# Two-layer attention block on eight cores: all four head groups of a self-attention batch turned by VectorE and DMA instead of two by TensorE, with V copied by ScalarE and a re-timed schedule

## The chip, the cores and the metric

One Trainium2 chip, 8 cores, one program on all of them, no exchange between cores: each core takes 8 of the 64 batch entries. The metric is the device time of the slowest core in microseconds (us). Each core has TensorE (PE in the rows, its weight loads PEld), VectorE (DVE), ScalarE (ACT), GpSimd (POOL) and SyncE (SP), which here only issues DMAs.

## The reference

Two layers, each with the same three blocks, on x of shape (64, 128, 128) and a context of shape (64, 77, 96), all float32:

```python
x = attn(ln(x, g1, b1), ln(x, g1, b1), Wq1, Wk1, Wv1, Wo1, bo1) + x   # self: 128 keys
x = attn(ln(x, g2, b2), context,       Wq2, Wk2, Wv2, Wo2, bo2) + x   # cross: 77 keys
h, gate = split(ln(x, g3, b3) @ Wff1 + bff1)
x = h * gelu(gate) @ Wff2 + bff2 + x
# attn: q = x Wq, k = c Wk, v = c Wv in 16 heads of 64; softmax(q k / 8) v, heads side by side, @ Wo + bo
```

## The kernel before, in words

A core holds its 8 batch entries in SBUF (128 tokens on the partitions, 128 channels free). For each head the product of Wq and Wk is made once per layer (items "p", tiles a_hi and a_lo); items "w" multiply it with the keys (w_hi, w_lo); a **unit** is four heads of one batch entry, so a batch entry has four units q = 0 to 3 (`UPB`), an attention has 32 (`UNITS`) and a layer 64. Nearly all products are made of three matmuls of rounded halves (`three`: hi x hi, lo x hi, hi x lo).

The program is written as **steps** S, one unit starting at each. Every engine walks through the same steps in its own order and waits on counting semaphores. For unit k, started at step k:

- step k: TensorE makes the scores (`make_scores`, tile sc_ps, two banks), VectorE takes the negative maximum (nmax, L1006)
- step k+1 (`EXP_LAG`): ScalarE makes the four exponentials with their sums (L864), VectorE the reciprocal (L1037), GpSimd scales the probabilities (L574)
- the probabilities must be turned (keys onto the partitions). Units q = 0 and 1 (`BY_SQUARES = 2`): at step k+2 (`SQUARES_LAG`) VectorE turns 32 x 32 squares inside the partitions (L984, STREAM_TRANSPOSE, into sq), then SP stores them to a DRAM buffer (L450, turns<-sq) and fetches them back in the order of the squares (L460, pt_sq<-turns, four DMAs of 64 KB for a self-attention unit, three for a cross one). Units q = 2 and 3: at step k+3 (`T_LAG`) TensorE turns four 128 x 128 blocks (L722, tr_ps) and ScalarE copies them (L875, pt)
- step 4b+7 (`PV_LAG = 4` after unit q = 3 of batch entry b): `weigh_values` (L745, ot_ps) in two halves of eight heads: half 0 uses units 0 and 1, half 1 units 2 and 3. ScalarE copies half 0 and VectorE half 1 (L400, ot)
- one step later (`Y_LAG = 5`) `project` (L757) in two halves; in self-attention both at one step, in cross-attention half 1 a step later (`in_two_steps`); then VectorE adds the residual (L956)

So, with b the batch entry whose scores are being made and i = S mod 4: the last unit of entry b-1 is made at i = 3, and its values are weighed at i = 3 of the next four steps.

Into these steps `Plan` puts the **items**: "w" by the tables `SELF_W_AT` and `CROSS_W_AT`, "v" (values of a batch entry, two halves, v_sb, copied by VectorE, L923), "p", "x" (normalised rows turned), "a" (feed-forward). The first item of a step goes right behind the scores, the others at its end (`plan.rest`). All items share three PSUM banks (it_ps) in a ring; `item_out` counts their copies and TensorE waits for it before it uses a bank again.

SP is a queue in order: weights of the next attention or layer are loaded between the stores and fetches; while SP waits for a store to land, nothing behind it is issued. The table of steps: 0 to 31 self, 32 to 63 cross, 64 to 73 the end of the feed-forward, with the next layer's opening in it (`PERIOD = 73`).

## Time and profile before

| | us |
|---|---|
| median of 3 runs | 421.0 (418.27 to 421.71) |
| the profiled execution, whole time | 418.58 |
| its span, slowest core (core 2) | 416.6 |
| spans of cores 0 to 7 | 415.2, 413.4, 416.6, 414.7, 413.4, 414.5, 415.1, 414.9 |
| TensorE busy, core 2 | 406.1 (97%) |
| VectorE, ScalarE, GpSimd busy | 328.6, 316.0, 171.2 |
| mean granted TensorE clock | 1.000 on every core, 0.996 on core 2 |

The profile is of one execution, on the slowest core unless said otherwise. A busy TensorE is one with a matmul in flight; matmuls overlap, so the distance from start to start is the price of one, not its duration.

### The profile page before, as it was taken

What the parts mean: (1) busy time and instruction counts of PE and PEld (TensorE: products, weight loads), DVE (VectorE), ACT (ScalarE), POOL (GpSimd) and SP (SyncE); (2) the same over time, 40 slices, a digit from 0 to 9 for tenths busy, and PEclk for the clock granted to TensorE, in tenths of its full rate; (3) what the DMA queues carried; (4) which work ended last, traced back from release to release, by engine and by line L of the source; (5) the groups of instructions that cost most, each with busy time, mean ns of one, the idle gap of its engine ahead of it and who ended that gap; (6) DMA issues with size and microseconds to landing.
All of it is one profiled execution on the core that took longest, in us unless ns stands there. A gap on an engine that the chain in (4) does not pass through costs nothing.

```text
span 416.6 us, 10571 instructions; the slowest of 8 cores (413.4 to 416.6 us)
## 1 busy us (share of the span) xinstructions
PE 406.1 (97%) x3446; PEld 366.0 (88%) x3446; DVE 328.6 (79%) x812; ACT 316.0 (76%) x1311; POOL 171.2 (41%) x220
## 2 busy tenths in 40 slices
PE   8899999999999999989999999999999999999997
PEld 8788988888899998878988899898889999888897
DVE  3999898797879877854779988888977798787654
ACT  3697978777888888875367978788887888878722
POOL 2456564442333764421203447443433235635220
PEclk9999999999999999999999999999999999999999
DMA  8945323324442234533120432321343222223201
GB/s 207 256 131 144 77 90 89 86 76 115 118 133 76 62 87 114 153 92 76 52 88 27 142 101 77 103 84 64 98 116 99 72 71 90 85 85 93 69 3 50
DMA packets 45237, 40.13 MB, mean 96 GB/s; under 512 B 6080, under 2 KB 38336, under 8 KB 45184
## 3 DMA queue, kind: packets, MB, share of 16 engines
q1 hardware_dynamic: 45184, 39.46, 33.0%
q8 instruction: 28, 0.46, 0.5%
q14 instruction: 25, 0.20, 0.2%
HBM read 24.24 MB, written 15.20 MB: 95 GB/s over the span
## 4 chain that ended last, share of the span: by engine, by line
PE 85%; DVE 6%; DMA 3%; ACT 2%; issue 2%; SPq 1%; DVEq 0%
PE ot_ps L757 13%; PE ot_ps L745 13%; PE it_ps L587 10%; PE it_ps L589 9%; PE it_ps L588 9%; PE sc_ps L587 7%; PE tr_ps L722 6%; PE sc_ps L588 6%; PE sc_ps L589 6%; DMA x<-in_x 2%; DVE w_lo L914 2%; PE it_ps L645 1%; PE tr_ps L772 1%; DMA turns<-sq 1%; PE it_ps L607 1%
## 5 line engine op out<-in xcount | busy, mean ns | idle before, releaser
L574 POOL TENSOR_TENSOR probs<-probs,rrec 128x308 f32<-128x308 f32 (+1 forms) x128 | 111.4, 871 | 184.9 <-DVE rrec L1037 183.1
L864 ACT ACTIVATE probs<-sc_ps,nmax 128x128 f32<-128x128 f32 (+1 forms) x512 | 171.4, 358 | 10.5 <-DVE nmax L1006 10.2
L864 ACT ACTIVATION_READ_ACCUMULATOR probs<-sc_ps,nmax 128x1 f32 x512 | 110.5, 216 | 0.0
L914 DVE TENSOR_TENSOR w_lo<-it_ps,w_hi 128x312 fp32r<-128x312 f32 (+1 forms) x128 | 73.1, 577 | 22.5 <-ACT w_hi L838 21.8
L838 ACT CAST w_hi<-it_ps 128x312 fp32r<-128x312 f32 (+1 forms) x128 | 64.7, 512 | 30.0 <-PE it_ps L589 27.0
L1006 DVE TENSOR_REDUCE nmax<-sc_ps 128x4 f32<-128x308 f32 (+1 forms) x128 | 73.2, 572 | 4.4 <-PE sc_ps L589 4.1
L757 PEld LDWEIGHTS ot_ps<-wo_sb,ot 128*128 128x128 f32 x512 | 63.0, 192 | 2.3
L757 PE MATMUL ot_ps<-wo_sb,ot 128*128 128x128 f32 x512 | 64.9, 275 | 0.0
L587 PE MATMUL sc_ps<-w_hi,xt_hi 128*128 128x312 f32 (+1 forms) x128 | 51.4, 401 | 0.0
L923 DVE COPY v_sb<-it_ps 128x512 f32<-128x512 f32 (+1 forms) x64 | 42.8, 672 | 5.5 <-PE it_ps L589 5.3
L875 ACT COPY pt<-tr_ps 128x512 f32<-128x512 f32 (+1 forms) x64 | 37.9, 592 | 11.6 <-PE tr_ps L722 11.3
L588 PE MATMUL sc_ps<-w_lo,xt_hi 128*128 128x312 f32 (+1 forms) x128 | 45.1, 352 | 0.0
L589 PE MATMUL sc_ps<-w_hi,xt_lo 128*128 128x312 f32 (+1 forms) x128 | 44.9, 351 | 0.0
L984 DVE STREAM_TRANSPOSE sq<-probs 128x512 f32<-128x512 f32 (+1 forms) x64 | 40.8, 637 | 2.8 <-POOL probs L574 2.7
L587 PE MATMUL it_ps<-xt_hi,a_hi 128*128 128x256 f32 x128 | 37.5, 293 | 3.2 <-DVE xt_lo L947 2.4
L722 PE MATMUL tr_ps<-ident,probs 128*128 128x128 f32 (+1 forms) x256 | 38.5, 272 | 0.0
L745 PE MATMUL ot_ps<-pt_sq,v_sb 128*64 128x128 f32 (+1 forms) x512 | 35.0, 279 | 1.7 <-DMA pt_sq<-turns 1.6
L589 PE MATMUL it_ps<-xt_hi,a_lo 128*128 128x256 f32 x128 | 36.0, 281 | 0.0
L588 PE MATMUL it_ps<-xt_lo,a_hi 128*128 128x256 f32 x128 | 36.0, 281 | 0.0
L722 PEld LDWEIGHTS tr_ps<-ident,probs 128*128 128x128 f32 (+1 forms) x256 | 31.6, 143 | 2.7
L745 PEld LDWEIGHTS ot_ps<-pt_sq,v_sb 128*64 128x64 f32 (+1 forms) x512 | 27.3, 136 | 7.6 <-issue 6.0
L745 PE MATMUL ot_ps<-pt,v_sb 128*64 128x128 f32 (+1 forms) x512 | 33.5, 273 | 0.0
(100 smaller groups left out, 793.7 us busy)
## 6 DMA issues: line engine op xcount, KB each, us to landing
pt_sq<-turns SPq DMA_DIRECT2D x192, 64.0 KB, 2.3
turns<-sq SPq DMA_DIRECT2D x32, 256.0 KB, 2.2
turns<-sq SPq DMA_DIRECT2D x32, 192.0 KB, 2.0
wo_sb<-in_wo SPq DMA_DIRECT2D x4, 512.0 KB, 6.7
raw<-in_wqk SPq DMA_DIRECT2D x8, 224.0 KB, 7.3
raw<-in_wqk SPq DMA_DIRECT2D x2, 512.0 KB, 5.6
hid<-in_wv SPq DMA_DIRECT2D x2, 512.0 KB, 6.0
raw<-in_w SPq DMA_DIRECT2D x4, 256.0 KB, 4.0
```

The source lines that it names most:

```text
L574: nc.gpsimd.tensor_tensor(pr, pr, rrec[:, k % PRING, :].unsqueeze(2).to_broadcast([P, HG, J]), ALU.mult).then_inc(probs_normed, 1)
L587: nc.tensor.matmul(out_, l_hi, r_hi, start=True, stop=False)
L588: nc.tensor.matmul(out_, l_hi, r_lo, start=False, stop=False)
L589: return nc.tensor.matmul(out_, l_lo, r_hi, start=False, stop=True)
L722: ins = nc.tensor.transpose(tr_ps[0:J, t * P:(t + 1) * P], probs[:, k % PRING, t, 0:J], ident[:])
L745: ins = nc.tensor.matmul(ot_ps[half][DH * (h % 2):DH * (h % 2) + DH, col:col + P], v_sb[0:J, ab % VRING, h * DH:(h + 1) * DH], turned_h, s ...
L757: ins = nc.tensor.matmul(y_ps[:, 0:P], ot[:, half, ch, :], wo_sb[:, n, c, :], start=(c == 0), stop=(c == CHUNKS - 1))
L838: nc.scalar.copy(w_hi[:, w_slot(g), cols], src[:, 0:ph.HI * ph.GJ]).then_inc(item_hi_s, 1)
L864: ins = nc.scalar.activation(probs[:, k % PRING, t, 0:ph.J], sc_ps[k % 2][:, t * ph.JP:t * ph.JP + ph.J], ACT.Exp, bias=nmax[:, k % PRING, ...
L914: nc.vector.tensor_tensor(w_lo[:, w_slot(g), cols], src[:, 0:ph.HI * ph.GJ], w_hi[:, w_slot(g), cols].bitcast(F32), ALU.subtract).then_inc ...
L923: nc.vector.tensor_copy(v_sb[0:J, ab % VRING, half * PS_BANK:(half + 1) * PS_BANK], src[0:J, :]).then_inc(item_out, 1)
L1006: nc.vector.tensor_reduce(nmax[:, k % PRING, :], sc_ps[k % 2][:, 0:HG * ph.JP].rearrange("p (h j) -> p h j", h=HG)[:, :, 0:ph.J], AX.X, AL ...
```

## The change

1. **Turning.** `BY_SQUARES` becomes (4, 2): in self-attention all four units go by VectorE's squares and DRAM; cross-attention stays at two. TensorE's transposes and ScalarE's copies of units 2 and 3 of self-attention go.
2. **Fetching in pairs.** Units 0 and 1 are fetched together by DMAs of 128 KB (four in self-attention, three in cross) when unit 2 (self) or 1 (cross) is stored; units 2 and 3 when unit 3 is stored. `moved` counts by pair.
3. **V.** Both halves of self-attention's V are copied by ScalarE (own counter `v_out`, `wait_copied` picks the counter); in cross-attention VectorE still does it. V items of even entries b > 0 go at 4b and 4b+1 (both at 4b+1 before), those of entry 0 at steps 1 and 2 (3 and 4 before).
4. **Projection in two steps** in self-attention too (all but the last entry). `LATE` allows a later step and is (0, 0).
5. **Tables** of w items; rows of group 1 a step later, in layer 0 their normalisation two steps later.
6. **Boundary.** At step CLOSING + 3 the w items go behind the feed-forward's projection and residuals.
7. **Loads.** w1 in four parts at steps 28 to 33, the next layer's Wv in four at 36 to 41, the next Wq and Wk in eight parts of 128 KB at 44 to 57 (four parts of 256 KB at 52 to 57 before). The split of Wv of layer 1 moves ten steps later.

```diff
-BY_SQUARES = 2
+BY_SQUARES = (4, 2)
+LATE = (0, 0)
-SELF_W_AT = {1: (0, 0, 2, 1, 1, 2, 1, 1), 2: (0, 0, 3, 1, 1, 1, 1, 1), 3: (0, 0, 3, 1, 1, 2, 0, 1)}
-CROSS_W_AT = (2 * [-7] + 3 * [-6] + 2 * [-4] + 3 * [-3] + 2 * [-2] + 2 * [-1] + 2 * [1],
+SELF_W_AT = {1: (0, 0, 0, 2, 2, 1, 2, 1), 2: (0, 0, 3, 0, 1, 1, 2, 1), 3: (0, 0, 3, 1, 1, 1, 1, 1)}
+CROSS_W_AT = ([-7] + 4 * [-6] + [-4] + 3 * [-3] + 3 * [-2] + 2 * [-1] + 2 * [1],
...
-                if (L, g) == (0, 1):
-                    self.rows(base, L, 0, g, moments=-6, norm=-2)
+                if g == 1:
+                    self.rows(base + 1, L, 0, g, moments=-2 if L else -4)
...
-                        self.put(base + n * UNITS + b * UPB + (2 * half if n else 1 + half * (b % 2) if b else 3 + half), ("v", L, n, b, half))
+                        self.put(base + n * UNITS + b * UPB + (2 * half if n else half if b % 2 == 0 and b else 1 + half), ("v", L, n, b, half))
...
 def in_two_steps(n, b):
-    return n == 1 and b < B - 1
+    return b < B - 1
...
+            def fetch_squares(L, n, b, pair):
+                squares, j_rows, ab = PHASES[n].squares, PHASES[n].J, att_batch(L, n, b)
+                start, stop = 2 * pair, min(2 * pair + 2, BY_SQUARES[n])
+                for q in range(start, stop):
+                    sp.wait_ge(stored[q], 16 * stores(q, ab))
+                if ab:
+                    sp.wait_ge(pv, 2 * (ab - 1) + pair + 1)
                 for j in range(squares):
                     rows = min(SQUARE, (j_rows - j * SQUARE + 15) // 16 * 16)
+                    sp.dma_start(pt_sq[j * SQUARE:j * SQUARE + rows, start * SQUARES:stop * SQUARES],
+                                 turns[start * P:stop * P, j].rearrange("(i c) x -> c i x", c=SQUARE)[0:rows]).then_inc(moved[pair], 16)
...
+            W1_PARTS_AT, WV_PARTS_AT = (28, 29, 32, 33), (36, 37, 40, 41)
+            RAW_PARTS_AT = (44, 45, 48, 49, 52, 53, 56, 57)
...
                     store_squares(*unit)
-                    if q:
-                        fetch_squares(L, n, b, q - 1, k - 1)
-                    if q == BY_SQUARES - 1:
-                        fetch_squares(*unit)
+                    if q == 2:
+                        fetch_squares(L, n, b, 0)
+                    if q == BY_SQUARES[n] - 1:
+                        fetch_squares(L, n, b, q // 2)
...
                 for half in range(2):
-                    pe.wait_ge(item_out, done("v", L, n, b, half))
+                    wait_copied(pe, "v", L, n, b, half)
+                    if BY_SQUARES[n] > 2 * half:
+                        pe.wait_ge(moved[half], moved_by(half, ab))
+                    if BY_SQUARES[n] < 2 * half + 2:
+                        pe.wait_ge(pt_s, turned_by_pe(k - UPB + 2 * half + 2))
...
+                rows_ahead = S % PERIOD == CLOSING + 3 and S > 0
                 for it in plan.rest.get(S, ()):
-                    item(it)
+                    if not (rows_ahead and it[0] == "w"):
+                        item(it)
...
+                if kind == "v" and it[2] == 0:
+                    _, L, n, b, half = it
+                    ab, J = att_batch(L, n, b), PHASES[n].J
+                    act.wait_ge(item_made, m + 1)
+                    if ab >= VRING:
+                        act.wait_ge(pv, 2 * (ab - VRING) + 2)
+                    nc.scalar.copy(v_sb[0:J, ab % VRING, half * PS_BANK:(half + 1) * PS_BANK], src[0:J, :]).then_inc(v_out, 1)
...
-                if kind == "v":
+                if kind == "v" and it[2] == 1:
```

## Rows read from the trace of the kernel before

**Rows 1.** The page: TensorE's busy time, and the chain that ended last.

```profile
PE 406.1 (97%) x3446; PEld 366.0 (88%) x3446; DVE 328.6 (79%) x812; ACT 316.0 (76%) x1311; POOL 171.2 (41%) x220
PE 85%; DVE 6%; DMA 3%; ACT 2%; issue 2%; SPq 1%; DVEq 0%
```

**Rows 2.** Self-attention stretches: length, busy PE, PEld, DVE, ACT, POOL, clock, DMA, GB/s.

```profile
16.70:112.60 95.90, 94.78 (x768) 83.94 (x767) 84.78 (x190) 79.46 (x321) 44.69 (x49) 1.00 0.40 107
...
217.00:310.00 93.00, 91.99 (x742) 82.18 (x741) 81.02 (x186) 76.61 (x306) 42.48 (x47) 1.00 0.30 90
```

**Rows 3.** Groups by line and shape: busy us, mean ns, idle before.

```profile
L984 DVE STREAM_TRANSPOSE sq<-probs 128x512 f32<-128x512 f32 x32 | 22.5, 705 | 0.0
L923 DVE COPY v_sb<-it_ps 128x512 f32<-128x512 f32 x32 | 21.3, 671 | 0.0
...
L875 ACT COPY pt<-tr_ps 128x512 f32<-128x512 f32 x32 | 19.2, 599 | 2.6 <-PE tr_ps L722 2.4
```

**Rows 4.** Timeline of TensorE, a projection, four transposes: start us, us, what.

```profile
61.06 1.95 PE L757 MATMUL ot_ps<-wo_sb,ot 128*128 128x128 f32 x16
...
66.88 0.29 PE L589 MATMUL it_ps<-xt_hi,a_lo 128*128 128x256 f32 x1
67.01 0.60 PE L722 MATMUL tr_ps<-ident,probs 128*128 128x128 f32 x4
67.36 0.36 PE L587 MATMUL it_ps<-xt_hi,a_hi 128*128 128x256 f32 x1
67.57 0.28 PE L588 MATMUL it_ps<-xt_lo,a_hi 128*128 128x256 f32 x1
```

**Rows 5.** Timeline, entries 1 and 7: scores and maximum at i = 1, weighing.

```profile
39.74 0.39 PE L589 MATMUL sc_ps<-w_hi,xt_lo 128*128 128x512 f32 x1
39.97 0.39 PE L587 MATMUL it_ps<-wv_hi,xt_hi 128*128 128x512 f32 x1
...
40.46 0.68 DVE L1006 TENSOR_REDUCE nmax<-sc_ps 128x4 f32<-128x512 f32 x1
...
47.51 1.04 PE L745 MATMUL ot_ps<-pt,v_sb 128*64 128x128 f32 x16
...
115.20 0.46 DVE L1006 TENSOR_REDUCE nmax<-sc_ps 128x4 f32<-128x308 f32 x1
...
120.11 1.04 PE L745 MATMUL ot_ps<-pt,v_sb 128*64 128x128 f32 x16
```

**Rows 6.** The page's DMA issues; issue and landing in layer 0's self-attention.

```profile
pt_sq<-turns SPq DMA_DIRECT2D x192, 64.0 KB, 2.3
turns<-sq SPq DMA_DIRECT2D x32, 256.0 KB, 2.2
...
L460 SPq DMA_DIRECT2D pt_sq<-turns x60: 302/432/2012, 26.0 to 112.5; - x60
DMA to landing us min/median/max: 1.9/2.5/4.5
...
L450 SPq DMA_DIRECT2D turns<-sq x16: 320/338/341, 23.1 to 110.2; - x16
DMA to landing us min/median/max: 2.1/2.3/3.9
```

**Rows 7.** Timeline of SP: eight fetches issued in layer 1.

```profile
230.28 3.74 SPq L460 DMA_DIRECT2D pt_sq<-turns  x8
```

**Rows 8.** End of layer 0's cross-attention: TensorE's wait, then stretches with its clock.

```profile
183.75 0.99 PE L745 MATMUL ot_ps<-pt_sq,v_sb 77*64 77x128 f32 x14 [1.59 <-DMA pt_sq<-turns]
...
186.00:188.00 2.00, 2.00 (x5) 1.56 (x6) 0.55 (x1) 1.98 (x7) 0.00 (x0) 0.50 0.25 71
188.00:190.00 2.00, 2.00 (x12) 1.81 (x11) 0.97 (x4) 0.69 (x2) 0.27 (x1) 0.78 0.40 81
```

**Rows 9.** The opening: normalisation on VectorE, then TensorE's wait.

```profile
13.98 1.64 DVE L995 TENSOR_SCALAR xn<-x,mv,rstd 128x128 f32<-128x128 f32 x2
...
16.27 0.39 PE L587 MATMUL it_ps<-xt_hi,a_hi 128*128 128x256 f32 x1 [0.48 <-DVE w_lo L914]
```

More of the change, by code:

```diff
@@ L1 @@
 from contextlib import ExitStack
+from itertools import accumulate
 import concourse.bass as bass
@@ L18 @@
 UPB = HEADS // HG
-BY_SQUARES = 2
-BY_PE = UPB - BY_SQUARES
+BY_SQUARES = (4, 2)
+LATE = (0, 0)
 SQ_RING = 2
@@ L197, in unit_at, with late, weighed_at, projected_at @@
     return L, n, u // UPB, u % UPB, L * LAYER_UNITS + T
+def late(n, b):
+    return LATE[n] if b < B - 1 else 0
 def in_two_steps(n, b):
-    return n == 1 and b < B - 1
+    return b < B - 1
+def weighed_at(S):
+    for lag in (PV_LAG, PV_LAG + 1):
+        unit = unit_at(S - lag)
+        if unit and unit[3] == UPB - 1 and lag == PV_LAG + late(*unit[1:3]):
+            return unit
+    return None
+def projected_at(S):
+    for lag in (Y_LAG, Y_LAG + 1, Y_LAG + 2):
+        unit = unit_at(S - lag)
+        if unit and unit[3] == UPB - 1:
+            L, n, b, q, k = unit
+            step = lag - Y_LAG - late(n, b)
+            if step == 0:
+                return unit, (0,) if in_two_steps(n, b) else (0, 1)
+            if step == 1 and in_two_steps(n, b):
+                return unit, (1,)
+    return None, ()
 def ff_batches_at(S, table):
@@ L332, in block_kernel @@
         turned, pt_s, squares_turned = sem("turned"), sem("pt_s"), sem("squares_turned")
-        stored, moved = ([sem(f"{what}{i}") for i in range(BY_SQUARES)] for what in ("stored", "moved"))
+        stored = [sem(f"stored{q}") for q in range(max(BY_SQUARES))]
+        moved = [sem(f"moved{pair}") for pair in range(UPB // 2)]
         pv, y_half = sem("pv"), sem("y_half")
@@ L353, in hi_lo_count, with wait_copied, by_squares, squares_no @@
             return HI_NO[it] + 1
+        def wait_copied(engine, *it):
+            signal, count = COPIED[it]
+            engine.wait_ge(signal, count)
+        COPIED, copies = {}, [0, 0]
+        for it in no:
+            by_act = it[0] == "v" and it[2] == 0
+            copies[by_act] += 1
+            COPIED[it] = v_out if by_act else item_out, copies[by_act]
         HI_NO = {it: i for i, it in enumerate(it for it in no if it[0] in "pw")}
+        def by_squares(k):
+            return k % UPB < BY_SQUARES[k % LAYER_UNITS // UNITS]
         def turned_by_pe(k):
-            return k // UPB * BY_PE + max(0, k % UPB + 1 - BY_SQUARES)
+            return TURNED_BY_PE[k]
+        def squares_no(k):
+            return SQUARED_UNITS.index(k)
+        def stores(q, ab):
+            return sum(BY_SQUARES[bb // B % 2] > q for bb in range(ab + 1))
+        def moved_by(pair, ab):
+            return 16 * sum(PHASES[bb // B % 2].squares for bb in range(ab + 1) if BY_SQUARES[bb // B % 2] > 2 * pair)
         def wait_probs_free(engine, k):
-            if k % UPB < BY_SQUARES:
+            if by_squares(k):
                 engine.wait_ge(squares_turned, squares_no(k) + 1)
@@ L818, in _ @@
                             ff_project(L, b, chunks)
+                for it in plan.rest.get(S, ()):
+                    if rows_ahead and it[0] == "w":
+                        item(it)
                 for it in plan.late.get(S, ()):
```

153 lines of the change are left out of this document (73 added, 80 removed).

## The prediction

> **What bounds the kernel now.** I read the page first, for who is busy and whose work makes up the chain that ended last. TensorE has a matmul in flight for 406.1 of 416.6 us and 85% of that chain is its own work [rows 1], so time is saved only by taking work from TensorE, and lost by any new wait in its queue. Second, the stretches: in the self-attention of layer 0 (95.9 us, 12.0 per batch entry) TensorE is busy 94.8, VectorE 84.8 and ScalarE 79.5; layer 1 is alike [rows 2]. The reader should see how little room the others have: if TensorE became 8% quicker, VectorE would be close behind. Third, the groups by line, for the price of what is moved [rows 3]. Fourth, the timeline, for what a transpose occupies [rows 4] and for how long the path from a unit's probabilities to its use may be [rows 5]. Last, SP and its DMAs [rows 6, 7].
>
> The sum is made against the profiled execution, 418.6 us (a span of 416.6 and 2.0 around it). The three runs have a median of 421.0 and reach from 418.3 to 421.7, so that execution is a good one. For this kernel I take 1% (4.2 us) as what a measurement tells from no change.
>
> **Turning (parts 1 and 3).** Each of 32 self-attention units loses four transposes. They are in flight for 0.60 us, but they overlap with what follows: from their start to the second matmul behind them it is 0.56 us (67.01 to 67.57), and the first of these two takes about 0.12 (the pitch ahead of them, 66.88 to 67.01), so their slot is 0.44 us [rows 4]. Bounds: 0.35 and 0.60. 32 x 0.44 = 14.1 us off TensorE (11.2 to 19.2). ScalarE loses 32 copies of 599 ns (19.2 us) and gains 32 V copies of the same shape out of PSUM: nothing either way. VectorE gains 32 transposes at 705 ns (22.5 us) and loses 32 V copies at 671 ns (21.3): +1.2 us [rows 3]. Per layer the stretch then holds 94.8 - 7.0 = 87.8 us of TensorE, 85.4 of VectorE and 79.5 of ScalarE [rows 2, 3]. TensorE stays the longest, by little.
>
> **The new wait.** The last unit (q = 3) of an entry is now turned by VectorE at i = 1, stored, fetched, and needed by half 1 of the weighing at i = 3, two steps later. Before, the last unit that took this road (q = 1) had four steps. If it is late, TensorE stands in `weigh_values` before half 1; queued behind it on TensorE are the rest items of that step and the scores of the next unit, and on VectorE the copy of half 1 and all that follows. So each such wait is paid in full.
>
> What the road takes, from the start of the maximum at i = 1: maximum 0.68 [rows 5], squares 0.705 [rows 3], issue 0.03, store 2.2 (2.1 to 3.9), then four issues: eight take 3.74 us, 0.47 each, so the last starts 1.4 after the first [rows 7], and its landing, 2.3 (1.9 to 4.5 for single ones) [rows 6]. A fetch now carries 128 KB instead of 64; the trace has none of that kind. The bound below is no difference, since a store of 256 KB lands as fast as a fetch of 64 KB; the bound above is one more issue time, 0.47, for the second half of the last one's bytes. I take 0.15, nearer to the store. Sum 7.5 us; with the quickest landings 6.9, in a crowd 8.5.
>
> What time there is: from the start of the maximum at i = 1 to half 1's first matmul. For entry 1 that is 47.51 - 40.46 = 7.05 us, for entry 7, whose steps already belong to cross-attention, 4.9 [rows 5]. The six others read the same way are 6.8 (entry 0), 6.6 (2), 7.05 (3), 7.9 (4), 7.2 (5) and 7.0 (6); layer 1's eight agree within 0.1. The change alters this room: two sets of transposes fall out of it (-0.88); half 1 of the projection moves into it, both halves are 16 records in 1.95 us, so half of that, 0.98 [rows 4] (parts 1 and 4); the first V half of an even entry leaves it (entries 1, 3, 5), three matmuls at 0.23 each [rows 5], -0.7; and w items move, six matmuls at 0.12 each, 0.7 [rows 4]: one out for entry 1, one in for entry 2, one small one (0.4) in for entry 6. Result: 6.9, 5.75, 7.4, 6.45, 8.0, 6.6, 7.5, 5.0 us.
>
> Against 7.5 this leaves waits of 0.6, 1.75, 0.1, 1.05, 0, 0.9, 0, 2.5 = 6.9 us per layer, 13.8 for both. Against 6.9: 7.6; against 8.5: 28.8. The room above begins with VectorE's maximum, which for entry 1 starts 0.3 us after the last score matmul's 0.39 us are over [rows 5]; a VectorE that has just stood still with TensorE starts it earlier, which gives some 0.2 back for each of the waits. I take 11 for both layers.
>
> **Projection in two steps (part 4).** The same 16 matmuls; it moves 0.98 us to where the room is. The residual of an entry comes one step later. The rows of the next group need it later still; no cost, and a wait of at most 1 us per layer if that cover were gone.
>
> **V items and w tables (parts 3 and 5).** ScalarE copies V behind a unit's exponentials, where VectorE copied it at once; three banks must turn over in 11 us per entry instead of 12. A wait for a copied bank is 0.48 us where it is to be seen [rows 9]; none more would be 0, one more in every other entry 4 us. I take 1, two in all, since the counts of copies on ScalarE stay as they are.
>
> **Opening (part 5).** VectorE's normalisation of group 1 takes 1.64 us ahead of copies that TensorE waits for (0.48 us) [rows 9]. It moves two steps on, and some of the wait with it: -0.8 (0 to -1.5, the other small waits of the opening with it).
>
> **Loads (part 7).** At the end of layer 0 a store landed late, behind two 256 KB parts of the next layer's weights that SP had just issued, and TensorE waited 1.59 us for the fetch behind it. After that wait its clock went from the full 2.4 GHz to 1.2 GHz: granted 0.50 in the stretch from 186 and 0.78 in the next: 2 x 0.50 + 2 x 0.22 = 1.4 us more [rows 8]. Only core 2 shows the fall, and it is 1.4 us behind the next core, so 1.4 is what the metric can gain from parts that are half as big and spread. The w1 and Wv parts cost SP eight issues instead of three, at some 0.43 each, as a fetch [rows 6], in steps where it waits anyway; part of one may sit ahead of a store of the new road (in the 8.5 above).
>
> **Boundary (part 6).** w items behind the feed-forward's residuals: the same work, TensorE is full there on either order. 0 (-1 to +1).
>
> **A page's rule.** The rows show a wait of 1.59 us and a half clock right behind it [rows 8]. The Trainium skill ("TensorE: Matmul & The Clock Gate", Part 1) says that the throttled state is the default and that activity releases it, so idle time brings it back; the trace agrees. By that rule waits of 1 to 3 us at every entry are dearer than their length; it is the third rival.
>
> **Sum.** 418.6 - 14.1 (transposes) - 1.4 (loads) - 0.8 (opening) + 11 (road through DRAM) + 1 (banks) = 414.3 us for an execution as good as the profiled one. The median of the runs lay 2.4 higher; half of that I put to waits behind the loads, now spread, and add 1.2: **415.5 us**.
>
> **Rivals.**
> 1. *The road is hidden* (waits of 4 to 8 us in all): landings of 2.0 as in the quickest stores, VectorE ahead. For it: the low ends of [rows 6]; against it: entry 7's room of 5 us. 404 to 411.
> 2. *The road takes what the transposes gave*, waits of 18 to 28 us: landings as in the upper half of [rows 6], the whole group of fetches behind one another. This ends on the other side: decided from a road of about 8.2 us on, where the waits reach 18 and the sum 422. 421 to 430. For it: single landings of 3.9 (a store) and 4.5 (a fetch) [rows 6].
> 3. *The clock falls after the waits.* Waits above about 1.6 us stand at entries 1 and 7 of both layers; four falls at 1.4 us [rows 8] on top of rival 2: 427 to 436. Against it: core 2 alone shows one, and a wait of 0.5 shows none [rows 9].
> 4. *VectorE is the bound.* It stands still for 11.1 us of the stretch now (95.9 - 84.8 [rows 2]). If those stay, the stretch takes 85.4 + 11.1 = 96.5 and nothing is gained but loads and opening: 417 to 421. Against it: that idle time is mostly waiting for TensorE and ScalarE, and shrinks with them.
>
> **How the numbers follow.** Chances: forecast (411 to 419) 0.36; rival 1 0.19; rival 2 0.23; rival 3 0.10; rival 4 0.12. Faster by over 1% (below 416.8): 0.27 of the forecast's share and all of rival 1: 0.46. Slower by over 1% (above 425.2): 0.11 of rival 2 and all of rival 3: 0.21. The rest 0.33. The range of 8 in 10 leaves out the lowest of rival 1 and the upper part of rival 3: 405 to 430; the likeliest case's own range is 411 to 419.
>
> **What would show it.** L722 with 128 rows gone, TensorE's busy time down by 14 to 19 us; L984 64 times at 128x512; waits of TensorE at L745 for pt_sq<-turns, longest at entries 1 and 7, in all about 11 us; no 1.5 us wait at the end of layer 0; the self-attention stretches at 93 to 95 us. The prediction is wrong if the waits are absent (rival 1), over 18 us (rival 2), if the granted clock is below 1.00 in a self-attention stretch (rival 3), or if TensorE waits for VectorE or ScalarE instead of the DMA (rival 4).

## The result and the profile after: 14% slower

The changed kernel takes 480.0 us (median of 4 runs, 477.3 to 480.4), the kernel before 420.0 in the same session: a ratio of 1.1435 [1.1391, 1.1479]. The forecast of 415.5 and its range up to 430 both missed, on the wrong side. In some executions the cores of one die run at a lower granted clock and take some per cent longer; the ratios leave these out, the medians in us don't.

The spans and clocks of the eight cores come first: no core and no die stands apart, so what follows is of the kernel and not of one core.

```profile
core 1: 463.5 us, clock 0.959
...
core 7: 478.5 us, clock 0.946
die 0 (median of its cores): 469.8 us, clock 0.953
die 1 (median of its cores): 473.1 us, clock 0.951
```

The page of the slowest core, 7: busy times, TensorE's clock in 40 slices, the chain that ended last, the weighing, VectorE's squares, and the DMA issues (KB each, median us to landing). They answer to [rows 1], [rows 3] and the top of [rows 6].

```profile
PE 415.1 (87%) x3318; PEld 366.4 (77%) x3318; DVE 328.0 (69%) x812; ACT 314.6 (66%) x1311; POOL 170.9 (36%) x220
...
PEclk9995979889899799999999998999989889999999
...
PE 50%; DMA 24%; DVE 8%; SPq 6%; POOL 5%; issue 5%; ACT 2%; POOLq 0%; DVEq 0%
...
L809 PE MATMUL ot_ps<-pt_sq,v_sb 128*64 128x128 f32 (+1 forms) x1024 | 72.3, 292 | 51.1 <-DMA pt_sq<-turns 51.0
...
L1057 DVE STREAM_TRANSPOSE sq<-probs 128x512 f32<-128x512 f32 (+1 forms) x96 | 63.3, 659 | 9.9 <-POOL probs L634 6.4
...
pt_sq<-turns SPq DMA_DIRECT2D x160, 128.0 KB, 2.9
turns<-sq SPq DMA_DIRECT2D x64, 256.0 KB, 3.1
```

The instructions changed as foreseen: 128 records fewer on TensorE, 32 more squares. But VectorE, ScalarE and GpSimd have the busy time that they had, and TensorE, which is to be 14 us less busy, is 9.0 us more (415.1 - 406.1). DMA makes up 24% of the chain where it was 3%. TensorE's time without a matmul grew from 416.6 - 406.1 = 10.5 to 478.5 - 415.1 = 63.4, by 52.9. So the span grew by 61.9 = 52.9 of standing + 9.0 of slower work.

Two stretches of self-attention, one of each layer (the columns of [rows 2]): TensorE is busy for 78 and 81% of them where it was busy for 99, and the granted clock is 0.90 and 0.95 of full.

```profile
16.50:152.50 136.00, 106.66 (x771) 90.78 (x769) 91.45 (x208) 86.81 (x358) 48.63 (x55) 0.90 0.47 139
265.00:373.00 108.00, 87.82 (x664) 75.30 (x663) 75.30 (x169) 71.82 (x293) 40.04 (x43) 0.95 0.50 147
```

Measured from the maximum of one stretch's first unit to that of the next, layer 0's self-attention grew from 95.9 to 128.0 us and layer 1's from 96.5 to 118.2; both cross-attentions grew, by 6.7 and 5.5 (their first steps hold the weighing of entry 7), the boundary between the layers fell from between 35.0 and 38.0 to 34.0, and the opening stayed at 16.5.

Who waits for whom (us in all, times, longest), core 7: nearly all standing is at one place.

```profile
DVE ot L452 <- PE ot_ps L809: 62.4, 26, 6.9
...
PE ot_ps L809 <- DMA pt_sq<-turns: 51.0, 20, 7.2
```

The 16 waits ahead of half 1 of the self-attention weighing sum to 48.5 us. One of them, entry 1 of layer 0, can be followed in the timelines of VectorE, SP and TensorE (start us, us; what [rows 5] and [rows 7] show of before). SP's line is L506 for a store and L518 for four fetches.

```profile
50.13 0.69 DVE L1079 TENSOR_REDUCE nmax<-sc_ps 128x4 f32<-128x512 f32 x1 [0.16 <-PE sc_ps L649]
50.74 0.70 DVE L1057 STREAM_TRANSPOSE sq<-probs 128x512 f32<-128x512 f32 x1
...
49.05 1.89 SPq L518 DMA_DIRECT2D pt_sq<-turns  x4
51.47 0.34 SPq L506 DMA_DIRECT2D turns<-sq  x1
54.61 1.78 SPq L518 DMA_DIRECT2D pt_sq<-turns  x4
...
60.09 1.30 PE L809 MATMUL ot_ps<-pt_sq,v_sb 128*64 128x128 f32 x9 [3.86 <-DMA pt_sq<-turns]
```

The reader should see the road from left to right: maximum at 50.13, squares until 51.44, store at 51.47 just behind the last of four fetches of the first pair (4 x 128 KB, issued from 49.05 to 50.94 and still in flight), landed when SP can go on at 54.6, then the second pair's four fetches, of which the last lands at 59.96. That is 9.96 us where 7.5 were priced. The same reading of all 16 entries has the medians 1.42 from the maximum to the end of the squares, 3.30 for the store (2.58 to 6.06), 4.82 from the first fetch's issue to the last landing (4.19 to 6.12), and 10.07 to half 1. The mean to half 1 is 10.49, since one entry took 14.6 and two took 12 to 12.7.

What the waits do to the clock: stretches of 4 us right behind six of the 16 waits. The waits ahead of them were 7.16, 3.86, 2.84, 0.99, 2.23 and 3.20 us.

```profile
43.70:47.70 4.00, 4.00 (x21) 3.29 (x22) 1.61 (x4) 0.00 (x0) 0.00 (x0) 0.50 0.02 6
60.10:64.10 4.00, 4.00 (x23) 3.38 (x24) 1.11 (x2) 0.00 (x0) 0.00 (x0) 0.50 0.08 28
77.00:81.00 4.00, 4.00 (x34) 3.53 (x35) 2.68 (x7) 1.31 (x6) 0.33 (x1) 1.00 0.08 30
...
110.70:114.70 4.00, 4.00 (x36) 3.54 (x37) 2.91 (x5) 2.47 (x11) 0.97 (x1) 1.00 0.15 55
125.90:129.90 4.00, 3.98 (x24) 3.38 (x25) 2.04 (x4) 0.31 (x2) 0.00 (x0) 0.57 0.08 29
322.30:326.30 4.00, 3.96 (x36) 3.59 (x37) 2.59 (x4) 1.21 (x6) 0.00 (x0) 1.00 0.10 36
```

At 0.50 (1.2 GHz) TensorE gets through 21 to 24 matmuls in 4 us, at 1.00 (2.4 GHz) through 34 to 36. The waits of 2.84 and 3.20 us left the clock at its full rate, one of 2.23 did not; of the 16 waits nine were followed by a lower one. A mean clock of 0.946 over 478.5 us is some 52 us at the half rate; TensorE had a matmul in flight for 37.7 of them.

### The profile page after: what moved, and what is told of

Same layout as the page of the kernel before. It is cut to its first block, busy times and chain, and to the rows that moved or that the text cites. A ratio compares the mean times of both kernels' runs of the same rounds, so it can differ in the third digit from the quotient of the medians.

```text
span 478.5 us, 10267 instructions; the slowest of 8 cores (463.5 to 478.5 us)
## 1 busy us (share of the span) xinstructions
PE 415.1 (87%) x3318; PEld 366.4 (77%) x3318; DVE 328.0 (69%) x812; ACT 314.6 (66%) x1311; POOL 170.9 (36%) x220
## 4 chain that ended last, share of the span: by engine, by line
PE 50%; DMA 24%; DVE 8%; SPq 6%; POOL 5%; issue 5%; ACT 2%; POOLq 0%; DVEq 0%
DMA turns<-sq 12%; DMA pt_sq<-turns 12%; PE ot_ps L809 10%; PE ot_ps L821 8%; SPq L518 5%; PE it_ps L647 4%; PE sc_ps L647 4%; PE it_ps L648 4%; PE it_ps L649 4%; PE sc_ps L649 3%; PE sc_ps L648 3%; POOL probs L634 3%; DVE sq L1057 3%; PE tr_ps L784 2%; PE tr_ps L836 1%
## 5 line engine op out<-in xcount | busy, mean ns | idle before, releaser
L809 PE MATMUL ot_ps<-pt_sq,v_sb 128*64 128x128 f32 (+1 forms) x1024 | 72.3, 292 | 51.1 <-DMA pt_sq<-turns 51.0
L809 PEld LDWEIGHTS ot_ps<-pt_sq,v_sb 128*64 128x64 f32 (+1 forms) x1024 | 60.2, 145 | 61.0 <-issue 59.9
L1057 DVE STREAM_TRANSPOSE sq<-probs 128x512 f32<-128x512 f32 (+1 forms) x96 | 63.3, 659 | 9.9 <-POOL probs L634 6.4
L821 PEld LDWEIGHTS ot_ps<-wo_sb,ot 128*128 128x128 f32 x512 | 67.1, 199 | 2.7 <-issue 0.2
L821 PE MATMUL ot_ps<-wo_sb,ot 128*128 128x128 f32 x512 | 69.1, 281 | 0.0
L452 DVE COPY ot<-ot_ps 128x512 f32<-128x512 f32 x32 | 22.0, 686 | 62.4 <-PE ot_ps L809 62.4
L911 ACT COPY v_sb<-it_ps 128x512 f32<-128x512 f32 x32 | 19.2, 601 | 30.6 <-PE it_ps L649 30.5
L647 PEld LDWEIGHTS sc_ps<-w_hi,xt_hi 128*128 128x128 f32 x128 | 25.0, 196 | 9.3 <-issue 6.6
L647 PEld LDWEIGHTS it_ps<-xt_hi,a_hi 128*128 128x128 f32 x128 | 24.9, 195 | 5.7 <-DVE w_lo L987 3.0
L649 PEld LDWEIGHTS sc_ps<-w_hi,xt_lo 128*128 128x128 f32 x128 | 25.4, 198 | 3.1
## 6 DMA issues: line engine op xcount, KB each, us to landing
pt_sq<-turns SPq DMA_DIRECT2D x160, 128.0 KB, 2.9
raw<-in_w SPq DMA_DIRECT2D x8, 128.0 KB, 3.4
```

Of the source, the lines that this page charges most:

```text
L647: nc.tensor.matmul(out_, l_hi, r_hi, start=True, stop=False)
L649: return nc.tensor.matmul(out_, l_lo, r_hi, start=False, stop=True)
L809: ins = nc.tensor.matmul(ot_ps[half][DH * (h % 2):DH * (h % 2) + DH, col:col + P], v_sb[0:J, ab % VRING, h * DH:(h + 1) * DH], turned_h, s ...
L821: ins = nc.tensor.matmul(y_ps[:, 0:P], ot[:, half, ch, :], wo_sb[:, n, c, :], start=(c == 0), stop=(c == CHUNKS - 1))
L1057: nc.vector.transpose(sq[:, m % SQ_RING, 0:squares].rearrange("p j (t c) -> p t j c", c=SQUARE), probs[:, k % PRING, :, 0:squares * SQUARE ...
```

## The experiments

All are made from the changed kernel unless a step of their own is named; each ratio is to the kernel before, run beside it.

### e1_two: the road through DRAM for two units instead of four

```
-BY_SQUARES = (4, 2)
+BY_SQUARES = (2, 2)
```

> Only the turning is undone: BY_SQUARES back to (2, 2), all else of the change stays (V on ScalarE, projection in two steps, tables, loads, boundary). Theory (the road through DRAM costs the 60 us): TensorE's waits for fetched squares go from 51 us to under 3, the granted clock returns to 1.00, and the time to 415 to 424 us; ScalarE carries the copies of turned blocks and of V both, some 89 of 96 us per self-attention, which may cost a few us. Rival (the other parts cost too): 435 us or more with TensorE waiting for ScalarE's copies.

Measured: 1.0125 [1.0073, 1.0178], clock 1.000 on seven cores and 0.992 on core 3, 3.4 us of waits for fetches. Of the 14% this one number brings 13: the transposes' new road costs it. What is left of the change costs another 1.2%.

### e3_three: three units

```
-BY_SQUARES = (4, 2)
+BY_SQUARES = (3, 2)
```

> BY_SQUARES = (3, 2): unit q = 3 goes back to TensorE's transposes and ScalarE's copy, units 0 to 2 by squares; the last unit on the road then has three steps. TensorE has 7 us more work than in the changed kernel, the DRAM traffic of self-attention falls by a quarter. Theory: waits under 8 us, clock near 1.00, 410 to 422 us. Rival (a road that grows with traffic whichever unit is last): 430 to 450.

Measured: 1.010 [1.0055, 1.0146]. The third unit has a step more of room, and half 1 hardly waits: the nine waits for fetches (7.9 us) all stand ahead of half 0, most of them in cross-attention. The page, the waits and layer 0's self-attention, core 7:

```profile
PE 400.5 (96%) x3382; PEld 358.3 (86%) x3382; DVE 321.1 (77%) x796; ACT 322.7 (77%) x1327; POOL 171.1 (41%) x220
...
PE ot_ps L809 <- DMA pt_sq<-turns: 7.9, 9, 1.6
...
15.80:112.70 96.90, 92.97 (x743) 81.16 (x742) 81.35 (x182) 83.75 (x331) 46.28 (x52) 1.00 0.51 150
```

The same stretch of e1_two, core 3:

```profile
15.90:114.50 98.60, 95.66 (x771) 84.36 (x770) 78.23 (x176) 87.28 (x338) 46.29 (x52) 1.00 0.36 109
```

TensorE has 64 transposes fewer. On the cores with a clock of 1.000 it is busy for 401.1 us on average, e1_two for 406.5: 5.4 less, 0.34 for each of 16 units. And this does show in the stretches: measured from first maximum to first maximum, the medians of the eight cores fall from 97.9 and 98.5 us (e1_two) to 96.6 and 95.8, by 4.0 us together. So most of the busy time is gained where the long road is out of the way. It doesn't show in the ratio, whose interval is wider than that, nor against the kernel before, whose stretches take 95.9 and 96.5: with two units the change's other parts cost as much (e10 to e12 say which). VectorE isn't full: 81.4 of 96.9 us.

### e4_filled: the wait filled with work

Sixteen products of the identity stand ahead of half 1's wait.

```
+                    if n == 0 and half == 1:
+                        for i in range(16):
+                            nc.tensor.matmul(ot_ps[1][:, 0:P], ident_r[:], ident_r[:], start=True, stop=True)
```

> The changed kernel with 16 products of the identity, about 1.9 us on TensorE, ahead of the wait of half 1 in self-attention (work added, results untouched). Theory (clock falls follow TensorE's idle time): each idle stretch is 1.9 us shorter, the mean granted clock rises from 0.95 to 0.98 or more, and the time falls by 5 to 15 us although work was added, since nearly every wait is longer than the filling. Rival (the clock does not depend on these waits): clock stays at 0.95 and the time is the same or a few us longer.

Measured: 1.1343 [1.1288, 1.1397]. TensorE, core 0:

```profile
PE 439.5 (94%) x3574; PEld 390.3 (83%) x3574; DVE 327.4 (70%) x812; ACT 315.2 (67%) x1311; POOL 171.1 (36%) x220
...
PE ot_ps L812 <- DMA pt_sq<-turns: 17.5, 11, 3.3
```

The clock rises to 0.974 to 0.985 on the cores (from 0.946 to 0.959), with the standing gone from 51.0 to 17.5 us: the clock follows the standing. The time falls by one point only. The road is as long as before (median 10.64 us; from the maximum to half 1 the 16 entries sum to 166.2 us where they had 167.8), so a higher clock can shorten only what lies outside it. How much of the time is owed to the clock alone is thus not settled by this run.

### e16_not_waited: half 1 doesn't wait for the road

```
-                    if BY_SQUARES[n] > 2 * half:
+                    if BY_SQUARES[n] > 2 * half and not (n == 0 and half == 1):
                         pe.wait_ge(moved[half], moved_by(half, ab))
...
+                        if n == 0 and half == 1:
+                            u -= 2
```

> The changed kernel with everything issued, but half 1 of the weighing in self-attention reads the turned blocks of units 0 and 1 instead of 2 and 3, so it does not wait for the last fetches (the values of heads 8 to 15 are thus weighed with the wrong probabilities; the fetch of the first pair waits for half 1 of the entry before). Theory (the wait and the clock after it are nearly the whole loss): 410 to 422 us, clock 1.00. Within that: 410 if the 14 us of transposes are gained once the road is hidden, as the sum of the prediction had it, 418 to 422 if VectorE and ScalarE hold the pace. Rival (the DMA traffic and SP's queue cost by themselves): 430 or more.

Measured: 1.0412 [1.0351, 1.0473], 434.9 us, clock 0.976 to 0.996. The wait and the clock behind it are thus worth 10 points of the 14, some 43 us. The waits of core 2 name what holds the rest:

```profile
DVE sq L1061 <- DMA turns<-sq: 20.3, 11, 3.3
```

VectorE waits 20.3 us for a store to land before it can overwrite its buffer of squares, of which there are two: a second wait on the same road. TensorE's next items wait for VectorE in turn.

### e17_not_waited_ring: e16 and a third buffer of squares

```
-SQ_RING = 2
+SQ_RING = 3
```

> e16_not_waited with three sq buffers (SQ_RING = 3) instead of two (the weighing of heads 8 to 15 again reads units 0 and 1). Theory (the ring of two is a second wait of the same road: before, two units in four used it and it never waited): VectorE's wait for stores falls from 13 to 20 us to under 3, the time from 435 to 414 to 422, with the transposes gained as far as VectorE and ScalarE allow. Rival (SP, which waits for each last store before it fetches, hands the delay on with any ring): 428 or more.

Measured: 1.0079 [1.0033, 1.0125], clock 0.991 to 1.000. The wait for the store is gone, and with it 3.3%. Page, waits and the first stretch of [rows 2], core 1:

```profile
PE 399.0 (95%) x3318; PEld 354.1 (84%) x3318; DVE 327.6 (78%) x812; ACT 314.2 (75%) x1311; POOL 171.0 (41%) x220
...
PE ot_ps L811 <- DMA pt_sq<-turns: 7.3, 6, 1.9
PE it_ps L647 <- DVE w_lo L991: 4.9, 7, 0.9
...
16.70:112.60 95.90, 91.96 (x721) 78.86 (x721) 85.28 (x192) 81.49 (x335) 46.08 (x52) 1.00 0.63 187
```

This is the change without the wait for its road (the stores and fetches still go), and it is still not faster than before. On the cores with a clock of 1.000 TensorE is busy for 395.5 us on average, against 405.1 before and 406.5 in e1_two, which has the same tables: the transposes of a unit were worth 11.0 / 32 = 0.34 us, just below my lower bound of 0.35, and 9.6 us are left against before. On core 1 its time without a matmul is 20.2 us, 9.7 more than before on core 2, in some twenty waits of 0.2 to 1.9 us, most of them for fetches (7.3 us) and for VectorE's w_lo (5.4). The self-attention stretches have medians of 97.2 and 95.4 us over the eight cores, 3.8 less than e1_two's and 0.2 more than before's. This run keeps the change's tables; with the old ones it was not made.

### e5_pair0_early: the first pair fetched a step earlier

```
-                    if q == 2:
+                    if q == 1 and BY_SQUARES[n] > 2:
                         fetch_squares(L, n, b, 0)
```

> In self-attention units 0 and 1 are fetched when unit 1 is stored, not when unit 2 is: their 512 KB have landed before the store of unit 3 starts. In the changed kernel that store takes 3.3 us (median of 16), the group of fetches behind it 4.9. Theory (the store is slow because that fetch is in flight, and SP is behind by its issues): the store falls to 2.3, the road from 10.2 to about 9.2, TensorE's waits from 51 to 35 to 40 us, the time to 455 to 468. Rival (the store is slow by itself, or by the other cores): store stays at 3 us, time within 5 us of 480.

Measured: 462.0 us (457.0 to 464.6), 18 less; the two shortest of its four runs, 457.0 and 459.8, are some 22 less. The last unit's store, with no fetch ahead of it, lands in 2.25 us (median of 16, the longest 6.11) instead of 3.30, and half 1's waits fall from 48.5 to 22.6. So a third of the excess was the first pair's fetches in the way of the last store. The second pair's four fetches still take 4.56. The waits of core 2, and the timelines of VectorE and SP in one place where a new one stands:

```profile
PE ot_ps L809 <- DMA pt_sq<-turns: 23.1, 14, 6.1
...
PE it_ps L647 <- DVE w_lo L987: 13.6, 9, 5.2
...
DVE sq L1057 <- DMA turns<-sq: 12.0, 3, 5.6
```

```profile
29.84 0.71 DVE L1057 STREAM_TRANSPOSE sq<-probs 128x512 f32<-128x512 f32 x1
37.40 0.71 DVE L1057 STREAM_TRANSPOSE sq<-probs 128x512 f32<-128x512 f32 x1 [5.62 <-DMA turns<-sq]
...
27.60 1.80 SPq L518 DMA_DIRECT2D pt_sq<-turns  x4
29.45 1.85 SPq L476 DMA_DIRECT2D hid<-in_wv  x1
31.34 0.90 SPq L506 DMA_DIRECT2D turns<-sq  x2
37.99 1.81 SPq L518 DMA_DIRECT2D pt_sq<-turns  x4
```

Unit 2's squares were ready at 28.0, unit 3's at 30.6. SP issued four fetches and a part of the weights first and came to both stores at 31.34; behind that traffic they landed after 6 us, and VectorE had no buffer for the next entry until 37.40. So entry 0 keeps a long road for another reason: a load in the same queue.

### e6_alone: e5 and units 2 and 3 each fetched behind their own store

```
+                    if n == 0 and q >= 2:
+                        fetch_squares(L, n, b, 1, alone=q)
```

> As e5_pair0_early, and units 2 and 3 are fetched each by itself: behind the store of unit 3 stand four DMAs of 64 KB instead of four of 128 KB. Theory (the pair was the under-priced term: four fetches of 128 KB are bound by what the queues move, four of 64 KB by issuing): the group behind the store takes 3.8 to 4.2 instead of 4.9, the road 8 us, waits 15 to 25 us, the time 430 to 448. Rival (size does not matter, number does): group stays near 4.9, time as e5_pair0_early or longer, since SP issues four more per entry.

Measured: 1.1813 [1.1729, 1.1897], slower still, though the last group of fetches is down to 3.82 us and the store at 2.37. SP's timeline, core 7; VectorE had unit 3's squares at 53.59:

```profile
50.63 0.34 SPq L506 DMA_DIRECT2D turns<-sq  x1
52.69 1.72 SPq L520 DMA_DIRECT2D pt_sq<-turns  x4
54.51 0.38 SPq L506 DMA_DIRECT2D turns<-sq  x1
56.87 1.72 SPq L520 DMA_DIRECT2D pt_sq<-turns  x4
```

SP waits 2 us for unit 2's store to land, issues its fetches, and only then comes to unit 3's store, 0.9 us late here and 2.75 in the median. Half the bytes per fetch gain 0.7 us; a store kept waiting behind the wait for another one costs four times that.

### e8_staggered: each unit fetched when the next one's store has gone out

From e6_alone; a fetch of unit q - 1 stands behind the store of unit q, so SP never waits for a store that has just gone.

```
+                    if n == 0:
+                        if q:
+                            fetch_squares(L, n, b, (q - 1) // 2, alone=q - 1)
+                        if q == 3:
+                            fetch_squares(L, n, b, 1, alone=3)
```

> All four units by squares, each fetched by itself with 64 KB DMAs, but one store behind: behind the store of unit 1 SP issues the fetch of unit 0, behind 2 that of 1, behind 3 that of 2 and then, once 3 has landed, that of 3. SP never waits for a store that has just been issued, except for the last. In e6_alone it did, and the last store stood 2.75 us in SP's queue. Theory (the road is made long by what shares SP's queue and the DMA engines with it): last store issued at once, store 2.3 to 2.8, group 3.8, road 8 us, TensorE's waits 10 to 20 us, time 430 to 448. Rival (traffic as such: sixteen DMAs of 64 KB are as slow as eight of 128): road 9 us or more, time 455 to 480.

Measured: 1.087 [1.0747, 1.0992], 452.0 us for the profiled execution. The delay is gone (0.07), the last group takes 3.66, the store 3.14 (four fetches of 64 KB now stand right ahead of it and four right behind), the road 9.06 where the change has 10.07, and half 1 waits for 28.6 us. Size and order of the fetches together are worth 24 us (1.1435 against 1.087), and the road is still 1.6 longer than priced.

### e2b_late: everything of self-attention's weighing one step later

The rows of cross-attention's first group need the last entry's residual, so they move along with it (e2_late, in which they didn't, would have stood still for good, and gave no time).

```
-LATE = (0, 0)
+LATE = (1, 0)
...
-            self.rows(cross - 9, L, 1, 0)
+            self.rows(cross - 8, L, 1, 0)
```

> LATE = (1, 0), and the rows of cross-attention's first group one step later, since the residuals they need come a step later. The road is left as it is, the room grows by a step of 2.8 us. Theory (a road of 10 us against a room of 6 to 9): the waits shrink by 2.8 us each to about 16 in all, of which the two last entries, unmoved, hold 7; clock 0.98 or more; 425 to 440 us. Rival (the road is bound by throughput and grows with the pace): waits above 35 us, time above 455.

Measured: 1.065 [1.0533, 1.0767], 449.2 us for the profiled execution, clock 0.969 to 0.992. A step of 3 us more takes 30.6 us of waits away: half 1 stands for 17.9 in all, nearly all of it at the first and the last entries (4.6 and 4.2 us in layer 0, 2.1 and 3.0 in layer 1) and once at entry 2 (3.3). But ScalarE now waits for the weighing with its V copies, and VectorE for stores, core 7:

```profile
ACT v_sb L911 <- PE ot_ps L809: 23.9, 6, 7.3
...
DVE sq L1057 <- DMA turns<-sq: 14.8, 10, 3.2
...
PE sc_ps L647 <- ACT probs L937: 10.0, 15, 1.4
```

### e7_late_alone, e9_staggered_late, e18_staggered_late_ring: the step later with other fetches

e7 is e2b with the fetches of e6, e9 is e8 with e2b's later step and V items of even entries a step later, e18 is e9 with `SQ_RING = 3`.

```
-                        self.put(base + n * UNITS + b * UPB + (2 * half if n else half if b % 2 == 0 and b else 1 + half), ("v", L, n, b, half))
+                        self.put(base + n * UNITS + b * UPB + (2 * half if n else 1 + half), ("v", L, n, b, half))
```

> LATE = (1, 0) with the fetches of e6_alone: the shorter road and the longer room together. Theory: waits of 2 to 6 us, at the last entry of each layer, clock at 1.00; TensorE's 14 us of transposes are then really gained: 404 to 414 us, faster than before by 1 to 3%. Rival (VectorE, at 85 us of work in a stretch of 88, holds the pace): 415 to 420 with TensorE waiting for VectorE's copies.

Measured: 1.1541 [1.1418, 1.1664]. The last store leaves 4.97 us late in SP's queue; the extra step can't pay for that. It confirms e6.

> e8_staggered with LATE = (1, 0), the rows of cross-attention's first group a step later, and the V items of even entries back to one step later, since in e2b_late ScalarE's V copies waited 24 us for a weighing that now comes in their own step. Theory (road 8 us, room 9 to 10): waits for the DMA under 6 us, all at the last entries, clock 1.00, time 415 to 425. If TensorE's 14 us are then not all gained, it is the rival VectorE and ScalarE hold the pace: the self-attention stretches stay at 95 us and more with no long wait in them, as in e3_three (96.9 us with 7 us less of transposes).

Measured: 1.071 [1.0605, 1.0815]: no better than e2b. Half 1 stands 17.2 us, and VectorE waits for its squares' buffer, core 1:

```profile
DVE sq L1062 <- DMA turns<-sq: 19.5, 17, 2.7
```

> e9_staggered_late (nothing left out) with SQ_RING = 3: there VectorE waited 19.5 us for stores. Theory: that wait falls under 4 us and the time from 450 to 432 to 442; the last entries' waits of 4 us and ScalarE's share stay. Rival: within 4 us of 450. Neither expects it below the kernel before.

Measured: 460.6 us (448.6 to 473.1), too far apart for a ratio; the profiled span is 446.8, e9's 447.7. The wait of e9 is no longer among the long ones and the time stays: half 1 waits for the fetches for 18.2 us, as in e9 (17.2), where it doesn't in e17. So as long as that wait stands, VectorE's wait for its buffer is hidden behind it. The last unit's store leaves 1.5 us late in the median, behind fetches (1.1 in e9).

### e10_two_v, e11_two_v_proj, e12_old_tables, e13_old_tables_single: the rest of the change, undone step by step

From e1_two, each from the one before it: V copied by VectorE again; the projection of self-attention in one step; the tables of w items and V steps and the rows of group 1 as before; each unit fetched by itself.

```
-                if kind == "v" and it[2] == 0:
+                if kind == "v" and False:
...
-    return b < B - 1
+    return n == 1 and b < B - 1
...
-SELF_W_AT = {1: (0, 0, 0, 2, 2, 1, 2, 1), 2: (0, 0, 3, 0, 1, 1, 2, 1), 3: (0, 0, 3, 1, 1, 1, 1, 1)}
+SELF_W_AT = {1: (0, 0, 2, 1, 1, 2, 1, 1), 2: (0, 0, 3, 1, 1, 1, 1, 1), 3: (0, 0, 3, 1, 1, 2, 0, 1)}
...
-                    self.rows(base + 1, L, 0, g, moments=-2 if L else -4)
+                    self.rows(base, L, 0, g, moments=-6, norm=-2)
...
-                    if q == 2:
-                        fetch_squares(L, n, b, 0)
+                    if q:
+                        fetch_squares(L, n, b, (q - 1) // 2, alone=q - 1)
```

> e1_two (two units by squares) with self-attention's V copied by VectorE again. Asks where the 1.25% lies by which e1_two is slower than the kernel before. Theory A (ScalarE, which in e1_two copies turned blocks and V both, 86 us in a stretch of 98): 417 to 419, most of it gone. Theory B (projection in two steps and tables): stays at 421 to 423.

Measured: 1.018 [1.0108, 1.0251], against 1.0125 [1.0073, 1.0178] for e1: the ratios are not told apart. The stretches are: with a clock of 1.000 in them on all eight cores, the two self-attentions go from medians of 97.9 and 98.5 us (e1) to 99.2 and 99.8. V on ScalarE is worth 2.6 us here.

> e10_two_v with the projection of self-attention in one step again; of the change only tables, opening rows, boundary and loads are left. Theory A: as e10_two_v within 1 us. Theory B: 416 to 418, no slower than before. If it is still 1% slower, the tables, the opening, the boundary or the loads hold it.

Measured: 1.0152 [1.0066, 1.0238]: no difference clear of the noise. The stretches have medians of 98.6 and 99.6 us, so that the projection in two steps costs some 0.8 us with two units.

> e11_two_v_proj with the w tables, the V steps and the rows of group 1 of the kernel before; of the change only the pairwise fetches (in both attentions), loads and boundary are left. Theory A (tables, V steps and rows hold the 1.5%: both self-attention stretches of e11_two_v_proj are 3 us longer than before): ratio 0.998 to 1.005. Theory B (pairs or loads): still 1.01 to 1.018.

Measured: 1.0071 [1.004, 1.0101]. The medians of the eight cores go from 98.6 and 99.6 us (e11) to 96.2 and 96.6, before's 95.9 and 96.5, and the boundary from 34.6 to 35.3. So the change's tables, V steps and rows cost 5.4 us in self-attention with two units by squares, and shorten the boundary by 0.7. With three units little of that cost is left: e3_three, with the change's tables, has 96.6 and 95.8 us, e14 below, with the old ones, 96.2 and 95.6.

> e12_old_tables with every unit fetched by itself as before; left are the loads in smaller parts and the boundary, which I had put at -1.4 and 0 us. Theory A: 0.993 to 1.000, a small gain. Theory B (pairs cost in cross-attention, where TensorE waits 3 to 4 us for fetched squares in e1_two and e11_two_v_proj): 3 to 5 us less than e12_old_tables.

Measured: 1.004 [1.0015, 1.0066]. This is the kernel before but for the loads in parts and the boundary: no gain from them. Two cores still show a clock of 0.992; their spans of 419.6 and 420.4 us are 3 us and more behind the rest.

### e14_three_old_tables, e15_four_old_tables: three and four units on the old tables

```
-BY_SQUARES = (2, 2)
+BY_SQUARES = (3, 2)      # e15: (4, 2); V on ScalarE and the projection in two steps for both
```

> Three units of self-attention by squares, V on ScalarE, projection in two steps, tables, V steps and rows of before, every unit fetched by itself. Theory (the road of the third unit has three steps and is hidden; TensorE really has 7 us less): 0.985 to 0.995, the first version faster than before. Rival (VectorE and ScalarE hold the pace of the stretch): 1.00 to 1.01, as e3_three, whose stretch of 96.9 us was no shorter than before's 95.9.

Measured: 1.0049 [1.0022, 1.0075]; with two units (e13) 1.004. Sixteen units lose their transposes and the time is the same; V and the projection changed along with them. TensorE is busy for 400.3 us against 405.2 in e13 (cores at 1.000), 4.9 less, but the stretches have 96.2 and 95.6 us against 95.9 and 96.6: only 0.7 of it is gained. TensorE's waits, core 6, are short:

```profile
PE ot_ps L811 <- issue: 5.0, 4, 2.2
PE ot_ps L811 <- DMA pt_sq<-turns: 2.3, 3, 1.3
```

> The changed kernel with four units by squares, but the tables, V steps and rows of before and every unit fetched by itself, one store behind and the last at once (as e8_staggered in self-attention). Theory (the road decides, the tables add 1.5%): 1.06 to 1.08, e8_staggered (1.087) less what tables cost. Rival (the tables of the change were right for this road): as e8_staggered or slower.

Measured: 1.1062 [1.1013, 1.1112], against 1.087 for e8 with the change's tables: with four units the new tables seem to help, with two they only cost. (e15 also fetches cross-attention's units one by one, where e8 fetches them in pairs; e12 and e13 put that at 0.3 points or less with two units.) No version run here is faster than the kernel before.

## Why the prediction was wrong

**The road was mis-sized; this is the step that failed.** The term was 7.5 us and measured 10.07 (median; mean 10.49). Of its parts, the way to the end of the squares held (0.68 + 0.705 = 1.39 priced, 1.42 measured), the store did not (2.2, measured 3.30) and the fetches did not (1.4 + 2.3 + 0.15 = 3.85, measured 4.82). I took the medians of before for a queue whose bytes in flight the change doubles: the first pair's 512 KB go out right ahead of the last store. e5 shows that this is the store's excess (2.25 without them), e6 and e8 that the size of the fetches is the other's (3.82 and 3.66 at 64 KB). My reading that a fetch of 128 KB costs 0.15 us more than one of 64 is where that hid; the last group costs 0.7 (e5 against e6, where little else differs) to 1.2 more (the change against e8). My bound of 8.5 had no working either: the slowest single landings of [rows 6], 3.9 and 4.5 us, put into the same sum give 11.4. The Trainium skill ("DMA: Bandwidth & Descriptors", Latency and other measured facts) ties the fixed cost of a DMA to the load on the memory: lighter load, smaller cost. The store of e5 agrees, 2.25 against 3.30 us; whether it is the memory or the queue ahead of it no run here separates.

**The rooms were too small, and this hid part of the miss.** They sum to 53.6 us per layer. Read in the changed kernel (from the maximum to half 1, less the wait ahead of it), they sum to 60.8 and 58.5; entries 3, 5 and 6 of layer 0 have 7.9, 8.4 and 8.9 where I had 6.5, 6.6 and 7.5. The roads sum to 167.8, so the waits are 167.8 - 119.3 = 48.5. My own working with 16 roads of 10.07 gives 161.1 - 107.2 = 54, or 51 after the 0.2 that each wait gives back; that it comes near is partly luck, since the mean road is longer than the median and the rooms were larger. How much of the rooms' 12 us is TensorE's lower clock is not separated. The slope, though, is as the working has it: with every entry waiting, each 0.1 us of the road is 1.6 us of the kernel. I saw the upper bound of 8.5 and gave it as a range of one term, and it moved the sum by 15. At the 8.2 from which I let rival 2 begin, my rooms give waits of 24 us, some 21 after the 0.2 each, and not the 18 that I wrote.

**The clock: the right mechanism, counted too small.** Rival 3 had four falls at 1.4 us; nine waits of 16 were followed by a lower clock, together some 52 us at the half rate; four falls at 1.4 us lost would be 11. The change's busy time is 23.1 us above what the prediction had (415.1 against 406.1 - 14.1). Of these 4.5 are the transposes (14.1 - 9.6), and the remaining 18.6 I put to the clock; half of the 37.7 us that TensorE worked at the half rate is 18.9, which agrees. The rule of the third rival, that standing is dearer than its length, held: 48.5 us of waits brought 18.6 us more of busy time. e4 shows the direction of the cause: the clock rises when the standing is filled. How much of those 18.6 us lengthened the kernel by itself is not separated; waits and clock together are worth some 43 us (e16).

**The transposes' 14.1 us were over-priced, and gained only in part.** In busy time they are worth 11.0 (e17 against e1, 0.34 a unit), and 9.6 against the kernel before. In time it depends on the tables: with the change's, three units instead of two shorten the stretches by 4.0 of 5.4 us (e1 to e3); with the old ones by 0.7 of 4.9 (e13 to e14). Both end at the length that the kernel before has, 192.4 us for its two stretches: 192.4 in e3, 191.8 in e14, 192.6 in e17. Rival 4 had nearly this outcome, 96.5 us for a self-attention stretch. Its reason is not shown: VectorE is busy for 80 to 85 of these 96 us. Each unit goes through a chain over four engines with a wait at each hand-over; which hand-over keeps the steps at their 3 us is open.

**Not on my list: the buffer of squares.** With four units by squares VectorE needs a buffer every step, and a store that takes 3.3 us and more holds one of two. e16 and e17 put it at 3.3% once the first wait is gone; while that wait stands, a third buffer gains nothing (e18 against e9).

**Small terms.** Opening: priced -0.8, measured 0 to 0.2 (first maximum at 16.54 on core 7 and 16.73 on core 2 before). Loads: priced -1.4, no gain (e13). Projection: priced 0, it costs some 0.8 with two units (e11). V on ScalarE and banks: priced +1; against V on VectorE it gains 2.6 with two units (e10). w tables, V steps and rows: priced within that 1, they cost 5.4 with two units (e12) and 0.6 with three (e3 against e14). Boundary: priced 0 with a gain of 1 at most; 35.0 to 36.1 before on the cores at 1.000, 34.0 to 34.1 after, of which 0.7 comes with the tables (e12).

**The sum in one line.** 414.3 + 37.5 (waits: 48.5 in the place of 11) + 23.1 (clock 18.6, transposes 4.5) + 5.6 (4.4 of other standing, 1.2 of small terms that didn't come) = 480.5 for the profiled execution; it took 480.2. Rivals 2 and 3 together led here; I gave them 0.33, priced both with a road of 8.5 at most, and cut the range inside the third.

## What to carry to other kernels

Where a step gets a new wait in each of n rounds, the forecast has slope n in that latency: price it with the traffic that the change itself puts in flight, store and fetches together, and take the wide end for the range. Ask of every buffer on the road how long it is held, and of every in-order queue which wait stands ahead of the urgent item. And before work is taken off the busiest engine at a price, try it free of the price (as e17): at 97% busy it may still not be what sets the step. Compare such a version with one that has the same schedule (e3 with e1, not with the kernel before), or the schedule's own price hides the gain.

## What the runs showed of the hardware

- A wait's length does not decide alone whether TensorE's clock falls: 2.23 us were followed by 0.57 and 2.84 by 1.00 (the stretches above). Waits of 1.64, 1.94 and 1.92 us in e17, core 1, were followed by these:

```profile
117.50:121.50 4.00, 2.92 (x28) 2.96 (x30) 1.61 (x5) 1.39 (x8) 1.21 (x2) 0.62 0.30 90
176.20:180.20 4.00, 2.96 (x38) 2.65 (x39) 1.59 (x4) 2.33 (x13) 0.75 (x2) 1.00 0.56 144
250.30:254.30 4.00, 3.03 (x32) 3.02 (x32) 0.98 (x3) 1.69 (x9) 3.09 (x4) 0.66 0.50 131
```

- A store of 256 KB behind four fetches of 128 KB in the same queue lands in 3.30 us instead of 2.25 (medians of 16; the longest is 6.1 in both runs, the change and e5).
- SP's queue keeps its order also where it waits: a wait for a store that has just gone out delayed the next store by 2.75 and 4.97 us in the median (e6, e7), more than the smaller fetches gained (0.7 from e5 to e6).
